# Scan of a state-space layer: VectorE scales x from PSUM, three accumulator banks, one bank for scores and projections, 28 of 60 scalings on GpSimd

### What does this kernel compute?

```python
xh = xBC[..., :HID].reshape(b, s, HEADS, HEAD_DIM)      # 64 heads of 8
B, C = xBC[..., HID:HID+128], xBC[..., HID+128:]        # one group, state 128
dA = dt * A
# per head: y[l] = sum over s <= l of (C[l].B[s]) * exp(sum of dA over s+1..l) * dt[s] * x[s]
y = ssd_chunk_scan(xh, dt, A, B, C, D)  + xh * D
y = y * silu(z)
y = y * rsqrt(mean(y*y) + 1e-5) * norm_w
x = x + y @ out_proj_w.T
```

### What was edited?

VectorE's scalings read the transposed x in its PSUM bank, and GpSimd's read the SBUF copy as before. x has three PSUM banks in turn (3 to 5) where it had one, and the accumulators three (0 to 2) where they had four. Scores and projections share bank 7. GpSimd takes every second step of the 15 (7 of a pair, 28 of 60) where it took every third (5 of a pair, 20 of 60). The scores of a tile are made apart from its transposes and later in the order, the fourth transpose of x comes after the second product, and the gating of an even tile is issued ahead of that step's scaling.

```diff
@@ mamba_scan
     def by_pool(n):
-        return n % STEPS in (2, 5, 8, 11, 14)
+        return n % STEPS % 2 == 1
     def acc(t):
-        return bank[t % 4][:]
+        return bank[t % 3][:]
+    def x_bank(t):
+        return bank[3 + t % 3][:]
@@ scale(eng, n)
-        return eng.tensor_tensor(by_head(scaled_of(n)), by_head(x_tok[:, src % 4, :]),
-                                 bc(fs[:, k, src, :], 2, HEAD_DIM), ALU.mult)
+        x_src = x_tok[:, src % 4, :] if by_pool(n) else x_bank(src)
+        return eng.tensor_tensor(by_head(scaled_of(n)), by_head(x_src), bc(fs[:, k, src, :], 2, HEAD_DIM),
+                                 ALU.mult)
+    def last_scale_by_vector(t):
+        return max(n for n, (u, k) in enumerate(products)
+                   if (u - 1 if k == CROSS else u) == t and not by_pool(n))
@@ TensorE
             def turn(t):
-                if t >= 1:
-                    pe.wait_ge(s_xtok, t)
+                if t >= 3:
+                    pe.wait_ge(s_xtok, t - 2)
+                    pe.wait_ge(s_scaled, scaled_by_vector(last_scale_by_vector(t - 3)))
                 for j in range(XB):
-                    m = pe.transpose(bank[4][:, P * j:P * j + P], xbc[:, j, P * t:P * t + P], ident)
+                    m = pe.transpose(x_bank(t)[:, P * j:P * j + P], xbc[:, j, P * t:P * t + P], ident)
                 m.then_inc(s_xt, 1)
+            def score(t):
                 if t >= 1:
                     pe.wait_ge(s_gs, t)
+                if t >= 4:
+                    pe.wait_ge(s_res, t // 2 * 2 - 4)
                 n = SEQ if t % 2 == 0 else P
-                pe.matmul(bank[5][:, 0:n], xbc[:, XB, P * t:P * t + P], xbc[:, XB + 1, P * t:P * t + n],
+                pe.matmul(bank[7][:, 0:n], xbc[:, XB, P * t:P * t + P], xbc[:, XB + 1, P * t:P * t + n],
                           start=True, stop=True).then_inc(s_g, 1)
@@ product(n)
                 if first:
-                    if t >= 4:
-                        pe.wait_ge(s_gate, t - 3)
+                    if t >= 3:
+                        pe.wait_ge(s_gate, t - 2)
@@ project(t)
                 pe.wait_ge(s_yts, t + 1)
+                pe.wait_ge(s_gs, min(t // 2 * 2 + 6, TILES))
@@ TensorE's order
-            for t in range(4):
+            for t in range(3):
                 turn(t)
+                score(t)
+            score(3)
             for n in range(len(products)):
                 product(n)
+                if n == 1:
+                    turn(3)
 ...
                     if j == 8:
                         turn(2 * p + 4)
-                    if j == 12:
+                    if j == 13:
+                        score(2 * p + 4)
+                    if j == 14:
+                        score(2 * p + 5)
                         turn(2 * p + 5)
@@ ScalarE: save_scores(t) is split from save_turned(t), and its order follows TensorE's
-                act.activation(g_all[:, t % 4, 0:n], bank[5][:, 0:n], ACT.Copy).then_inc(s_gs, 1)
+                act.activation(g_all[:, t % 4, 0:n], bank[7][:, 0:n], ACT.Copy).then_inc(s_gs, 1)
@@ VectorE's order
                 apply_decay(n)
+                if j == 14:
+                    gate(2 * p)
                 if n + STEPS < len(products) and not by_pool(n + STEPS):
                     scale(dve, n + STEPS).then_inc(s_scaled, 1)
 ...
-                if j == 14:
-                    gate(2 * p)
```

More of the change, by code:

```diff
@@ L620, in save_turned, with save_scores @@
                     act.wait_ge(s_skip, t - 3)
-                act.activation(x_tok[:, t % 4, :], bank[4][:], ACT.Copy).then_inc(s_xtok, 1)
+                act.activation(x_tok[:, t % 4, :], x_bank(t), ACT.Copy).then_inc(s_xtok, 1)
+            def save_scores(t):
                 n = SEQ if t % 2 == 0 else P
@@ L642, in save_y @@
                 act.activation(yt[:, t % 2].rearrange("p j t -> p (j t)"), bank[6][:], ACT.Copy).then_inc(s_yts, 1)
-            for t in range(4):
+            for t in range(3):
                 save_turned(t)
+                save_scores(t)
+            save_scores(3)
+            save_turned(3)
             for p in range(SETS + 1):
@@ L653, in _ @@
                     save_turned(2 * p + 4)
+                    save_scores(2 * p + 4)
+                    save_scores(2 * p + 5)
                     save_turned(2 * p + 5)
```

### What does the profiler show before the change?

How to read it: one execution, slowest core, us unless ns; L and a number is a source line. 1 busy time by engine, 2 the same in 40 slices (tenths; PEclk the granted TensorE clock), 3 DMA queues, 4 the chain that set the end, 5 groups by cost and what they waited for, 6 DMA issues and landing times. The chain is left out here.

```text
span 700.3 us, 9662 instructions
## 1 busy us (share of the span) xinstructions
PE 551.7 (79%) x2893; PEld 321.5 (46%) x2893; DVE 443.4 (63%) x974; ACT 278.7 (40%) x614; POOL 328.5 (47%) x291
## 2 busy tenths in 40 slices
PE   2997488888658999993796666676498999999991
PEld 1444135334423444441454655566254566656650
DVE  5894998986433444456587999975843445545541
ACT  3677011110222343331786656740223444444430
POOL 2002956542202333333862766634034677878762
PEclk9999799999979999998898999986558999999996
DMA  7001000000059121130000000005568865545547
GB/s 235 1 0 46 0 0 0 1 0 1 1 132 260 45 57 56 46 109 0 1 0 6 1 1 2 1 1 174 185 209 260 201 135 82 89 79 81 83 63 202
DMA packets 37179, 49.86 MB, mean 71 GB/s; under 512 B 6808, under 2 KB 27432, under 8 KB 37136
## 3 DMA queue, kind: packets, MB, share of 16 engines
q1 hardware_dynamic: 24944, 34.46, 16.3%
q0 software_dynamic: 9024, 12.71, 11.1%
q10 hardware_dynamic: 3168, 2.16, 1.0%
HBM read 38.46 MB, written 10.85 MB: 70 GB/s over the span
## 5 line engine op out<-in xcount | busy, mean ns | idle before, releaser
L1452 POOL DMA_INDIRECT moe_sums_dram<-slot_out,slot_row x47 | 76.4, 1626 | 40.9 <-ACT slot_out L1521 27.1
L1785 PE MATMUL banks<-moe_gate_up,slot_x_turned 128*128 (+1 forms) x188 | 92.2, 613 | 0.0
L979 POOL TENSOR_TENSOR moe_hidden<-moe_activated,moe_scores_spread 128x512 f32<-128x512 f32 x28 | 35.9, 1283 | 95.7 <-DVE moe_activated L1131 64.4
L553 PE MATMUL banks<-scaled_x,g_masked 128*128 128x512 f32 x112 | 59.8, 642 | 16.4 <-DVE banks L663 16.2
L1680 DVE TENSOR_SCALAR slot_gate<-banks 128x256 f32<-128x256 f32 x47 | 20.0, 425 | 81.7 <-PE banks L1785 81.7
L2212 POOL TENSOR_TENSOR probs_lo<-probs,probs_hi 128x768 f16<-128x768 f32 x32 | 52.5, 1642 | 30.8 <-ACT probs_hi L2238 30.8
L1444 POOL DMA_INDIRECT slot_x<-moe_rows_dram,slot_row x47 | 46.9, 998 | 40.1 <-DVE slot_row L1651 26.1
L1113 DVE TENSOR_TENSOR moe_hidden_lo<-moe_hidden,moe_hidden_hi 128x512 f16<-128x512 f32 x28 | 19.4, 693 | 60.6 <-ACT moe_hidden_hi L1005 60.6
L1503 ACT ACTIVATE slot_sigmoid<-slot_gate 128x256 f32<-128x256 f32 x47 | 19.6, 417 | 90.5 <-DVE slot_gate L1680 90.5
L1803 PE MATMUL banks<-moe_down,slot_hidden_turned 128*128 (+1 forms) x188 | 49.1, 384 | 1.4 <-ACT slot_hidden_turned L1509 1.4
L179 PE MATMUL banks<-moe_xt_hi,moe_gate_up_hi 128*128 128x512 f16 x112 | 43.3, 386 | 8.4 <-DVE moe_activated L1131 8.4
(11 more groups left out here) (318 smaller groups left out, 1407.7 us busy)
## 6 DMA issues: line engine op xcount, KB each, us to landing
moe_gate_up<-moe_gate_up_dram SPq DMA_DIRECT2D x16, 512.0 KB, 4.5
moe_down<-moe_down_dram SPq DMA_DIRECT2D x16, 256.0 KB, 2.8
moe_raw_gate_up<-moe_gate_up_dram SPq DMA_DIRECT2D x14, 256.0 KB, 2.8
moe_scores_spread<-moe_scores_dram SPq DMA_DIRECT2D x4, 512.0 KB, 9.6
moe_raw_down<-moe_down_dram SPq DMA_DIRECT2D x14, 128.0 KB, 2.1
w_in_raw<-w_in_dram SPq DMA_DIRECT2D x2, 672.0 KB, 7.4
moe_sums_dram<-zero_rows SPq DMA_DIRECT2D x1, 1152.0 KB, 5.9
residual<-x_dram SPq DMA_DIRECT2D x4, 256.0 KB, 4.4
```

Of the source, the lines that this page charges most:

```text
L553: pe.matmul(acc(t), weights, scaled_of(n), start=first, stop=(k == 0), skip_group_check=True).then_inc(s_lvl, 1)
L979: pool.tensor_tensor(hid[:, h, :], act_out[:, h, :], row, ALU.mult).then_inc(s_hid, 1)
L1452: pool.indirect_dma_start(sums_dram[j % 2], bass.IndirectOffsetOnAxis(ap=slot_row[:, j:j + 1], axis=0), y[:, j % 4, :], None, compute_op=A ...
L1785: m = pe.matmul(out.rearrange("p (c f) -> p c f", f=P), xgt[:, j % 3, k, :], w_gu[:, bass.ds(4 * e, 4), k, :], start=False, stop=k == KT - 1)
```

### How fast was the old version?

| what | value |
|---|---|
| median of three runs | 701.31 us (701.28 to 701.42) |
| profiled execution: its time, its span | 702.5 us, 700.3 us |
| TensorE busy, of the whole span | 551.7 us (79%) |
| VectorE busy | 443.4 us (63%) |
| GpSimd busy | 328.5 us (47%) |
| ScalarE busy | 278.7 us (40%) |
| L663, VectorE's decay in place in PSUM, 60 times | 41.1 us, mean 690 ns |

### Faster or slower?

The edit saved 1.2% of the run time.

The changed kernel takes 691.16 us (median of four runs, 688.96 to 693.05) against 701.29 us for the kernel before beside it (698.57 to 701.42): a ratio of 0.988, 95% interval 0.9843 to 0.9917. It is faster by about 10 us. The profiled execution took 690.0 us, its span is 688.2 us.

What follows compares the result with a forecast made beforehand. The prediction held the kernel bound by VectorE's and TensorE's alternation, and by VectorE alone at the scan's start. Gains of 7.5 + 3.5 + 3 = 14 us from 701.3 gave 687.3 us, between 682.5 and 693.5.

Steps and rivals of the forecast that it cites:

- The collision: VectorE's scalings: 1,075 ns from SBUF against the gate's 680 ns, taken as a collision with GpSimd that a PSUM operand avoids.
- The start: Start of the scan: eight scalings take 5.4 us, third product starts near 72.8 us rather than 80.34, gaining 7.5 us.
- The rest of the first of the scan's four pairs of tiles: First pair, 72 to 97 us: with scalings short, half of the remaining waits go, about 3.5 us.
- The later pairs: Last three pairs: VectorE loses some 21 us over all pairs, but TensorE is nearly full, so 3 us together.
- What follows the scan should only move forward.: After the scan: stages only start earlier; no gain or loss of their own was counted.
- The way to the other side: Scan: three accumulators and one shared bank cause waits, 2.4 us for seven tiles, 17 us, so 704 us; slower: 0.04.

### Why was the prediction right, and where terms were off?

The main cause of the gain is the place of one operand. VectorE's scaling with both inputs in SBUF ran beside GpSimd's masks and scalings and took 1.42 us in the block at the start of the scan, while TensorE waited 8.7 us for the first decay; with x in PSUM it takes 0.61 us from one to the next. With x put back into SBUF and all else of the change kept, the block of eight went from 4.87 to 11.27 us, the scan from 96.1 to 106.9 us, and the kernel to 699.36 us against 702.07 us for the kernel before (ratio 0.9975, interval 0.9939 to 1.0011). With PSUM for the first block alone the kernel took 696.27 us, so the block brings a part of the gain and the later scalings the rest.

- The collision was argued from 1,075 ns for the scaling and 680 ns for the gate, which has an operand in PSUM. Right: 679 ns after. GpSimd gained too, 1,295 to 1,083 ns. The Trainium skill, in "SBUF — State Buffer", section "Who interferes with whom", states that a VectorE instruction with two SBUF inputs contends with a GpSimd instruction that reads SBUF, and that one with at most one SBUF input, outside the modes that use two ports, does not. The trace agrees, 1,075 against 679 ns.
- The start: with the block of scalings short, GpSimd's first scaling sets the pace, and the scan's third product comes 7.5 us sooner. Right, in the path too (the second product waited 2.31 us for that scaling): 16.19 us from the first transpose became 8.64 us, 7.55 us less (7.3 us in a second profile, where it was 8.91 us).
- The rest of the first of the scan's four pairs of tiles, 3.5 us, as half of the waits that are left there. The number was met in one profile, and by luck: from the third product to the second pair's first decay 22.27 us became 18.87 us, 3.4 us less, and 20.50 us in the other, 1.8 us less. But the waits hardly changed. The rows of that stretch in the kernel before, in the changed one and in its second profile (the length, the busy time of TensorE first among the engines, its granted clock third from the end):

```profile
80.34:102.61 22.27, 19.57 (x44) 7.63 (x45) 20.77 (x31) 1.64 (x4) 14.68 (x13) 0.87 0.00 0
```

```profile
73.98:92.85 18.87, 16.64 (x45) 6.58 (x44) 16.54 (x28) 2.93 (x6) 18.87 (x18) 1.00 0.00 0
```

```profile
72.78:93.29 20.51, 17.80 (x44) 7.16 (x44) 16.92 (x29) 2.94 (x6) 20.00 (x19) 0.93 0.00 0
```

TensorE sat idle for 2.70 us of it before, and for 2.23 and 2.71 us after. It was its busy time that fell, by 2.9 and 1.8 us, with 44 or 45 matmuls in each row: in the kernel before the first two took 2.08 us together, at a granted clock of 0.50, where the changed kernel's first eight took 4.14 us at 1.00. The clock had fallen while TensorE waited for the first decay, so this gain too comes with the short block: with x put back into SBUF the clock was 0.72 between 70 and 80 us, and the same stretch was

```profile
78.82:102.64 23.82, 19.65 (x43) 7.79 (x44) 21.43 (x29) 2.34 (x5) 22.15 (x18) 0.88 0.00 0
```

with 19.65 us of busy time for TensorE, as before the change. The forecast named the clock of 0.80 between 72 and 97 us but gave it no term. Nor does 3.5 us follow from the waits: TensorE was idle for 11.0 us of that stretch, 8.3 us of them before the third product, and half of the 2.7 us left is 1.4 us.

- The later pairs, 3 us. This term was mis-sized: 1.0 us in both profiles (69.61 us became 68.63 and 68.59 us). The 21 us taken from VectorE's scalings (42.3 to 21.2 us) came back in part as waits: VectorE's decays waited 17.5 us in all for TensorE's products, after 12.3 us before. Leaving out all 24 later scalings, 16.3 us of VectorE work, shortened the whole scan by 3.0 us only.
- "What follows the scan should only move forward." Not quite: from the last decay to the end of the span it was 528.1 us before and 526.7 and 529.0 us in two profiles of the changed kernel, so that stretch alone moves a total by a microsecond or two either way. The forecast of 687.3 us lay 3.9 us under the median: 2.0 us of that are the later pairs, and the rest is within what two profiles of the changed kernel differ by, 1.9 us in the first pair and 2.3 us after the scan.
- The way to the other side, 17 us of waits from three accumulators and the shared bank, came to little, as the waits of the changed kernel's scan show (who waited for whom: us in total, times, longest; L694 is the decay, L715 the gate, L594 the projection):

```profile
DVE banks L694 <- PE banks L569: 17.5, 20, 1.7
...
PEld banks L569 <- DVE y L715: 2.7, 3, 1.4
...
PE banks L594 <- DVE residual L721: 1.8, 4, 0.7
```

The first of these lines is the wait of the decays above; in the kernel before it was

```profile
DVE banks L663 <- PE banks L553: 12.3, 16, 1.7
```

TensorE's weight loads waited 2.7 us for a gate, three times, and its projections 1.8 us for a residual (2.8 us before). The share of scalings on GpSimd did not bring the gain either: with the split of before, 20 of 60, the changed kernel took 689.00 us beside 691.94 us.

### What carries over to other kernels?

Where VectorE and GpSimd both work from SBUF, look at the mean of the same VectorE operation with one operand in PSUM: the difference is what moving an operand can win on each operation, and here the other engine gained as well. It is worth most where VectorE alone holds everything up. Of the 10.7 us that the scan lost when x was put back into SBUF, 6.4 us lay before the first decay, 3.1 us in the first pair and 1.2 us in the three later pairs, where TensorE is busy for about nine tenths of the time and VectorE's shorter work returns as its wait. Where such a block leaves TensorE idle for long, look at the granted clock behind it as well, and price the matmuls there apart from the waits. Shares of work between the two engines did not have to be moved to get the gain.

### What did the runs show of the hardware?

Small VectorE operations with two SBUF operands suffer as well. The same 128x64 operation (L707) in the changed kernel's timeline, first beside GpSimd's scalings, with the line of these, and later alone:

```profile
71.39 7.32 POOL L517 TENSOR_TENSOR scaled_x<-x_tok,source_factors 128x512 f32<-128x512 f32 x7
...
77.82 0.97 DVE L707 SCALAR_TENSOR_TENSOR diag_coef<-dt,g_diag,D_rows 128x64 f32<-128x64 f32 x1
```

```profile
98.51 0.28 DVE L707 SCALAR_TENSOR_TENSOR diag_coef<-dt,g_diag,D_rows 128x64 f32<-128x64 f32 x1
```

It took 0.97 against 0.28 us. In a second profile it took 1.79 us, beside a longer GpSimd operation:

```profile
77.15 1.94 POOL L795 TENSOR_TENSOR w_out<-w_out,norm_w 128x1024 f32<-128x1024 f32 x1
...
77.38 1.79 DVE L707 SCALAR_TENSOR_TENSOR diag_coef<-dt,g_diag,D_rows 128x64 f32<-128x64 f32 x1
```

Both times it ended 0.08 us after the GpSimd operation that was running when it started, once the last of the seven scalings (78.79 after 78.71 us), once L795 (79.17 after 79.09 us). What it lost there went by what was left of that operation and not by its own length. Such operations are what is left of the collision in the first pair.

Not all of the time of two colliding operations is serial. With x in PSUM and 20 of the 60 scalings on GpSimd, as in the kernel before, ten VectorE scalings took 6.07 us, and GpSimd's four masks and five scalings beside them 4.42 and 5.21 us:

```profile
66.16 4.42 POOL L769 TENSOR_TENSOR g_masked<-pair_masks,g_scores 128x384 f32<-128x384 f32 x4 [52.23 <-ACT g_scores L655]
70.52 5.21 POOL L517 TENSOR_TENSOR scaled_x<-x_tok,source_factors 128x512 f32<-128x512 f32 x5
```

One after another that would be 15.7 us (an estimate from these three durations). In the kernel before, with x in SBUF, the same operations (the last of GpSimd's ends at 79.13 us) ran within VectorE's 14.24 us, so about 1.5 us did overlap.

In the kernel before TensorE's granted clock fell to 0.50, the lower of its two levels (1.2 GHz), in the 8.7 us in which it waited for the first decay, and stayed there past 84 us (busy time by stretch, then the granted clock):

```profile
76.00:80.00 4.00, 0.00 (x0) 0.00 (x0) 4.00 (x4) 0.00 (x0) 4.00 (x4) 0.50 0.00 0
80.00:84.00 4.00, 3.43 (x4) 1.00 (x4) 3.99 (x5) 0.00 (x0) 4.00 (x3) 0.50 0.00 0
84.00:88.00 4.00, 4.00 (x7) 1.42 (x6) 3.21 (x7) 0.00 (x0) 2.61 (x4) 0.72 0.00 0
88.00:92.00 4.00, 3.14 (x11) 1.36 (x10) 3.96 (x9) 0.05 (x1) 2.66 (x3) 1.00 0.00 0
```

The changed kernel stayed at 1.00 between 72 and 147 us in one profile and showed 0.72 between 70 and 76 us in the other, where L707 also took its 1.79 us; the first pair differs by 1.9 us between these two profiles without any edit. From the third product on the difference is 1.6 us: TensorE was busy for 1.2 us longer in the second profile, at a clock of 0.93 in place of 1.00, and idle for 0.5 us longer. Why the clock fell in one profile and not in the other stays open.
